# Softplus sums on GpSimd, one wide Square per scan slot, dt and B products in one row pair, and new engine orders, in a state-space, attention and FFN kernel

**Trace summary.** The page is one execution under the profiler, slowest core; times in us unless marked ns, Lnnn a source line. Parts: engine busy times, 40 slices in busy tenths (PEclk is TensorE's granted clock), DMA queues, the critical chain, the costliest instruction groups (busy, mean ns, idle before and its releaser), DMA issues. The chain is left out here.

```text
span 2387.1 us, 40867 instructions
## 1 busy us (share of the span) xinstructions
PE 2074.3 (87%) x12844; PEld 1296.4 (54%) x12844; DVE 2055.3 (86%) x3876; ACT 1893.9 (79%) x3800; POOL 1210.0 (51%) x1804
## 2 busy tenths in 40 slices
PE   2448898998989899898989989898998989889887
PEld 1115556464655646465565646556564656646574
DVE  7988998979889897989989798998979899897734
ACT  5779887897978789797878979787897978867453
POOL 7114454545545454554546455454645555464744
PEclk8669899999999999999999999999999999999999
DMA  3542422323132232313223232322223132221000
GB/s 84 134 113 54 107 56 66 83 60 92 47 105 56 70 79 63 89 47 104 56 71 79 65 87 50 102 56 75 75 66 85 52 100 56 70 70 34 5 6 12
DMA packets 104452, 165.98 MB, mean 70 GB/s; under 512 B 15459, under 2 KB 34095, under 8 KB 104239
## 3 DMA queue, kind: packets, MB, share of 16 engines
q1 hardware_dynamic: 104238, 163.37, 25.7%
HBM read 146.55 MB, written 16.78 MB: 68 GB/s over the span
## 5 line engine op out<-in xcount | busy, mean ns | idle before, releaser
L1399 DVE TENSOR_TENSOR_SCAN scan_bufs<-scan_bufs,inp_bank 128x512 f32<-128x512 f32 x512 | 617.8, 1207 | 4.9 <-ACT scan_bufs L794 4.4
L1108 PE MATMUL bank<-w_gu,f_xqT 128*128 128x512 f32 x1024 | 496.6, 630 | 36.3 <-ACT f_xqT L857 35.1
L787 ACT ACTIVATE scan_bufs<-scan_bufs,a_rows 128x512 f32<-128x512 f32 x512 | 371.5, 725 | 54.8 <-DMA scan_bufs<-dt_copy 54.5
L1123 PE MATMUL bank<-w_dn,f_hqT 128*128 128x256 f32 x1536 | 357.9, 383 | 8.6 <-ACT f_hqT L857 8.6
L1108 PEld LDWEIGHTS bank<-w_gu,f_xqT 128*128 128x128 f32 x1024 | 201.1, 202 | 269.1 <-issue 265.0
L1409 DVE TENSOR_TENSOR scan_bufs<-scan_bufs,c_bank 128x512 f32<-128x512 f32 x512 | 343.1, 670 | 1.2
L794 ACT ACTIVATE scan_bufs<-scan_bufs 128x512 f32<-128x512 f32 x512 | 323.6, 632 | 3.9
L1123 PEld LDWEIGHTS bank<-w_dn,f_hqT 128*128 128x128 f32 x1536 | 284.3, 190 | 77.3 <-issue 26.0
L688 POOL TENSOR_TENSOR f_h<-f_h,f_h_scale 128x704 f32<-128x704 f32 x128 | 178.1, 1391 | 283.8 <-DVE f_h L1274 283.8
L710 POOL TENSOR_SCALAR_AFFINE_SELECT masked_scores<-masked_scores 128x512 f32<-128x512 f32 x256 | 168.8, 685 | 217.1 <-ACT masked_scores L857 216.8
L699 POOL TENSOR_TENSOR f_h<-f_h,f_h_lean 128x704 f32<-128x704 f32 x128 | 216.1, 1688 | 122.2 <-DVE f_h L1460 113.1
(11 more groups left out here) (196 smaller groups left out, 4408.3 us busy)
## 6 DMA issues: line engine op xcount, KB each, us to landing
scan_bufs<-dt_copy SPq DMA_DIRECT2D x512, 256.0 KB, 4.1
xp<-L_attn_a_x SPq DMA_DIRECT2D x16, 512.0 KB, 4.1
dt_copy<-dt SPq DMA_DIRECT2D x32, 256.0 KB, 2.8
out<-x SPq DMA_DIRECT2D x64, 128.0 KB, 3.5
w_attn<-L_attn_b_W_attn SPq DMA_DIRECT2D x1, 768.0 KB, 4.9
masked_scores<-L_ffn_w_gate SPq DMA_DIRECT2D x1, 704.0 KB
masked_scores<-L_ffn_w_up SPq DMA_DIRECT2D x1, 704.0 KB
f_h<-L_ffn_w_down SPq DMA_DIRECT2D x2, 352.0 KB, 11.1
```

What stands on the lines that cost most here:

```text
L787: nc.scalar.activation(half, half, ACT.Exp, scale=a_rows[:, c, at:at + 1]).then_inc(root_ready, 1)
L1108: last = nc.tensor.matmul(to[:, :], f.xqT[:, k, :], w_gu[:, k, g, lo:hi], start=(k == 0), stop=(k == DH - 1))
L1123: last = nc.tensor.matmul(to[:, 0:D], f.hqT[:, k, :], w_dn[:, k, :], start=(k == 0), stop=(k == FK - 1))
L1399: nc.vector.tensor_tensor_scan(half, half, inp[:, :], 0.0, ALU.mult, ALU.add)\
```

**Old kernel.**

| what | value |
|---|---|
| time, median of 3 runs | 2393.36 us (2391.63 to 2760.46) |
| profiled execution, its own time | 2388.81 us |
| span of the profile | 2387.1 us |
| TensorE (PE) busy | 2074.3 us, 87% |
| VectorE (DVE) busy | 2055.3 us, 86% |
| ScalarE (ACT) busy | 1893.9 us, 79% |
| GpSimd (POOL) busy | 1210.0 us, 51% |
| granted TensorE clock, mean | 0.956 of full speed |
| DMA, mean | 70 GB/s |

**Task.**

```python
def attn_a(x, w_in, w_x, w_dt, b_dt, A_log, Dp):       # x: layernormed, D_STATE = 16, DT_RANK = 64
    x_in = x @ w_in
    dt_low, Bm, Cm = split(x_in @ w_x, [64, 80])
    dt = softplus(dt_low @ w_dt + b_dt) * (0.1 - 0.001) + 0.001
    A = -exp(A_log)
    def step(h, inp):
        dtt, ut, bt, ct = inp
        dA = dtt[:, :, None] * A
        h = exp(dA) * h + einsum('bdn,bn,bd->bn', dA, bt, ut)[:, None, :]
        y = einsum('bdn,bn->bd', h, ct) + Dp * ut
        return h, y
    return scan(step, 0, (dt, x_in, Bm, Cm))            # over the 512 tokens

def ffn(x, w_gate, w_up, w_down):                       # F = 704, fp4_linear rounds x and w by blocks of 16
    return fp4_linear(silu(fp4_linear(x, w_gate)) * fp4_linear(x, w_up), w_down)

def attn_b(x, ...):                                     # causal linear attention, 16 heads, elu + 1 features
    ...

x = x + attn_a(_layernorm(x), ...)
x = x + ffn(_layernorm(x), w_gate, w_up, w_down)
x = x + attn_b(_layernorm(x), ...)
x = x + ffn(_layernorm(x), w_gate, w_up, w_down)
```

**Change tried.** VectorE's step `sum` goes; relu and log are added on GpSimd (`log0`, `log1`), and the factor DT_SPAN moves from dt into the constants of the decay rates and of `a_rep`. Square takes both halves of a slot in one instruction and is a part of its own (Q, 16 to a batch). The products for dt, B and C use 64 rows each; the second half of dt stands right before B, on the other 64 rows. All places in the orders are new; batches 0, 1, 14 and 15 have shifts and gaps of their own, and the places of the first batch's and the weights' steps are given in beats.

```diff
-HEAD_BEAT = 0.6
+HEAD_BEAT = 1.0
...
-PARTS_AT = {"P": (0, 0, 1), "M": (32, 1, 32), "D": (32, 2, 16), ...}
+PARTS_AT = {"P": (0, 0, 1), "M": (32, 1, 32), "Q": (33, 2, 16), "D": (32, 2, 16), ...}
+GAPS = {(0, 'G'): -0.719, (1, 'P'): -95.189, (0, 'Y'): -0.888, ...}
+SHIFT = {0: {"pe": {("G", "sum"): -0.817, ("Y", "turn"): 2.986, ...}, ...}, 1: {...}, 14: {...}, 15: {...}}
...
-P_USES |= {"dt0": ("dt0", "act", "abs0"), "dt1": ("dt1", "act", "abs1"), "G": ("G", "dve", "inp")}
+P_USES |= {"dt0": ("dt0", "act", "abs0"), "dt1": ("B", "act", "abs1"), "G": ("G", "dve", "inp")}
...
-    at = start_of(engine, part, step, t)
-    if b == NB - 1 and part in LAST_AT:
-        first, gap = LAST_AT[part]
-        at += first - PARTS_AT[part][0] + t * (gap - PARTS_AT[part][1])
-        at += LAST_SHIFT.get(engine, {}).get((part, step), 0.0)
+    at = start_of(engine, part, step, t) + t * GAPS.get((b, part), 0.0)
+    at += SHIFT.get(b, {}).get(engine, {}).get((part, step), 0.0)
...
-                                   minus_half[:, 0:1].unsqueeze(2).broadcast_to([P, DH, NS]), ALU.mult)\
+                                   half_span[:, :].unsqueeze(2).broadcast_to([P, DH, NS]), ALU.mult)\
...
+                elif step in ("log0", "log1"):
+                    h = int(step[-1])
+                    wait_drained(pool, "P", b, 0, f"dt{h}")
+                    pool.wait_ge(p_ln_ready[h], upto(b, 1, 0))
+                    pool.tensor_tensor(sp_pos[h][:, :], sp_pos[h][:, :], dt[:, h, :], ALU.add)\
+                        .then_inc(p_log_ready[h], 1)
...
-            def square(b, m):
-
-                n, h = divmod(m, DH)
-                half = bar[slot_of(b, n)[0]][:, h, :]
-                act.wait_ge(root_ready, upto(b, HALVES, m))
-                nc.scalar.activation(half, half, ACT.Square).then_inc(bar_ready, 1)
+            def square(b, n):
+
+                both = bar[slot_of(b, n)[0]].rearrange("p h t -> p (h t)")
+                act.wait_ge(root_ready, upto(b, HALVES, DH * n + 1))
+                nc.scalar.activation(both, both, ACT.Square).then_inc(bar_ready, 1)
...
-                    nc.scalar.activation(sp_pos[h][:, :], src[:, :], ACT.Relu, bias=b_dt_span[:, h:h + 1],
-                                         scale=DT_SPAN).then_inc(done, 1)
+                    nc.scalar.activation(sp_pos[h][:, :], src[:, :], ACT.Relu, bias=b_dt[:, h:h + 1])\
+                        .then_inc(done, 1)
...
-                    last = nc.tensor.matmul(to[:, :], sel_bc[:, 0, :], low[:, :], start=True, stop=True)
-                elif step in ("dt0", "dt1"):
-                    h = int(step[-1])
+                    beside, beside_done = take("P", b, 0, "dt1", ["low"])
+                    nc.tensor.matmul(beside[:, :], w_dt[0:RANK, P:2 * P], low[0:RANK, :], start=True, stop=True)\
+                        .then_inc(beside_done, 1)
+                    last = nc.tensor.matmul(to[:, :], sel_bc[RANK:P, 0, :], low[RANK:P, :], start=True, stop=True)
+                elif step == "dt0":
                     to, done = take("P", b, 0, step, ["low"])
-                    last = nc.tensor.matmul(to[:, :], w_dt[:, h * P:(h + 1) * P], low[:, :],
-                                            start=True, stop=True)
+                    last = nc.tensor.matmul(to[:, :], w_dt[0:RANK, 0:P], low[0:RANK, :], start=True, stop=True)
...
-                elif step in ("sum0", "sum1"):
+                elif step in ("dt0", "dt1"):
 
                     h = int(step[-1])
                     dve.wait_ge(p_soft_ready, upto(b, DH, h))
-                    nc.vector.scalar_tensor_tensor(dt[:, h, :], sp_exp[h], DT_MIN / DT_SPAN - 1.0, dt[:, h, :],
-                                                   ALU.add, ALU.add).then_inc(p_sum_ready, 1)
-                elif step in ("dt0", "dt1"):
-
-                    h = int(step[-1])
-                    dve.wait_ge(p_sum_ready, upto(b, DH, h))
-                    wait_drained(dve, "P", b, 0, f"dt{h}")
-                    nc.vector.scalar_tensor_tensor(dt[:, h, :], dt[:, h, :], DT_SPAN, sp_pos[h][:, :],
-                                                   ALU.mult, ALU.add).then_inc(p_dt_ready, 1)
+                    dve.wait_ge(p_log_ready[h], upto(b, 1, 0))
+                    nc.vector.scalar_tensor_tensor(dt[:, h, :], sp_exp[h], DT_MIN / DT_SPAN - 1.0, sp_pos[h][:, :],
+                                                   ALU.add, ALU.add).then_inc(p_dt_ready, 1)
...
-                dve.wait_ge(bar_ready, upto(b, HALVES, m))
+                dve.wait_ge(bar_ready, upto(b, NS, n))
```

More of the change, by code:

```diff
@@ L35 @@
 HALVES = NS * DH
-N_SETUP_POOL = 33
+N_SETUP_POOL = 34
 PIECES = 8
 TURNS = PIECES + 4
-HEAD_BEAT = 0.6
-def pieces(step, first, gap, which):
-    return [(first + gap * n, "W", i, step) for n, i in enumerate(which)]
+HEAD_BEAT = 1.0
 HEAD = {
[L48 to L64, removed]
[5 rows of a table removed]
[L70 to L75, removed]
-}
@@ L80 @@
-PARTS_AT = {"P": (0, 0, 1), "M": (32, 1, 32), "D": (32, 2, 16), "G": (32, 4, 8), "S": (48.95, 16, 2), "Y": (65.0, 1, 2), "R1": (66, 3, 4), "R2": (95.7, 7, 4)}
-LAST_AT = {"R1": (66, 3), "R2": (94.7, 4)}
-LAST_SHIFT = {
[6 rows of a table removed]
-    },
-    "dve": {
[10 rows of a table removed]
-    },
-    "act": {
[7 rows of a table removed]
-    },
-    "pool": {
[5 rows of a table removed]
-    },
-    "sp": {
-        ("R2", "down"): 9.347,
+    "sp": [
+        (38.977, "P", 0, "load"), (-70.85, "P", 0, "keep0"), (-46.269, "P", 0, "keep1"),
+    ],
+    "dve": [
[17 rows of a table added]
+    ],
+    "pool": [
[8 rows of a table added]
+    ],
+    "act": [
[13 rows of a table added]
+    ],
[7 rows of a table added]
+    ],
+}
@@ new lines @@
+PARTS_AT = {"P": (0, 0, 1), "M": (32, 1, 32), "Q": (33, 2, 16), "D": (32, 2, 16), "G": (32, 4, 8), "S": (48.95, 16, 2), "Y": (65.0, 1, 2), "R1": (66, 3, 4), "R2": (95.7, 7, 4)}
+GAPS = {(0, 'G'): -0.719, (1, 'P'): -95.189, (0, 'Y'): -0.888, (1, 'G'): -0.177, (0, 'R1'): 0.017, (1, 'Y'): -0.631, (0, 'R2'): -0.033, (1, 'R1'): 0.006, (1, 'R2'): -0.02, (14, 'P'): -26.45, (14, 'G'): -0.188, (15, 'P'): 34.798, (14, 'Y'): 5.89, (15, 'G'): -0.218, (14, 'R1'): 0.06, (15, 'Y'): 0.184, (14, 'R2'): -0.013, (15, 'R1'): -0.063, (15, 'R2'): 0.067, (0, 'M'): -0.001, (0, 'S'): 7.215, (1, 'M'): 0.004, (1, 'S'): -1.217, (14, 'M'): -0.008, (14, 'S'): -1.903, (15, 'M'): -0.001, (15, 'S'): -1.618, (0, 'Q'): -0.008, (1, 'Q'): 0.049, (14, 'Q'): 0.007, (15, 'Q'): -0.02, (0, 'D'): 2.318, (1, 'D'): -0.717, (14, 'D'): 0.011, (15, 'D'): -0.006}
@@ new lines @@
+SHIFT = {
[7 rows of a table added]
+        },
+        "dve": {
[11 rows of a table added]
+        },
+        "act": {
[8 rows of a table added]
+        },
+        "pool": {
[5 rows of a table added]
+        },
+        "sp": {
+            ("D", "spread"): -63.56, ("R2", "down"): 0.319,
+        },
+    },
[9 rows of a table added]
+        },
+        "dve": {
[13 rows of a table added]
+        },
+        "act": {
[14 rows of a table added]
+        },
+        "pool": {
[6 rows of a table added]
+        },
+        "sp": {
+            ("P", "load"): -40.098, ("P", "keep0"): -25.206, ("D", "spread"): 1.648, ("P", "keep1"): 0.187,
+            ("R2", "down"): 0.607,
+        },
+    },
[9 rows of a table added]
+        },
+        "dve": {
[13 rows of a table added]
+        },
+        "act": {
[14 rows of a table added]
+        },
+        "pool": {
[6 rows of a table added]
+        },
+        "sp": {
+            ("P", "load"): 0.398, ("P", "keep0"): -0.472, ("D", "spread"): -0.487, ("P", "keep1"): 0.259,
+            ("R2", "down"): 25.632,
+        },
+    },
[9 rows of a table added]
+        },
+        "dve": {
[13 rows of a table added]
+        },
+        "act": {
[14 rows of a table added]
+        },
+        "pool": {
[6 rows of a table added]
+        },
+        "sp": {
+            ("P", "load"): 1.08, ("P", "keep0"): 0.14, ("D", "spread"): 0.012, ("P", "keep1"): 0.397,
+            ("R2", "down"): 29.373,
+        },
@@ L128 @@
     "sp": {
-        ("P", "load"): -24.91, ("P", "keep0"): 0.981, ("P", "keep1"): 5.167, ("D", "spread"): -29.206,
-        ("R2", "down"): -1.737,
+        ("P", "load"): -24.224, ("P", "keep0"): 3.132, ("P", "keep1"): 6.265, ("D", "spread"): -28.484,
+        ("R2", "down"): -1.047,
     },
     "pe": {
[7 rows of a table removed]
[7 rows of a table added]
     },
     "act": {
[14 rows of a table removed]
[14 rows of a table added]
     },
     "dve": {
[13 rows of a table removed]
[13 rows of a table added]
     },
     "pool": {
[5 rows of a table removed]
[6 rows of a table added]
     },
@@ L302, in build @@
         evenodd = sb("evenodd", [P, 2])
-        one_col, minus_one, eps_col = (sb(n, [P, 1]) for n in ("one_col", "minus_one", "eps_col"))
+        one_col, minus_one, eps_col, half_span = (sb(n, [P, 1]) for n in ("one_col", "minus_one", "eps_col", "half_span"))
         warm = sb("warm", [P, 1])
@@ L309, in build @@
```

(43 more changed lines are left out.)

**Effect.** Change in run time: -3.1%.

The changed kernel takes 2318.47 us (median of 4 runs, 2316.7 to 2323.44) against 2394.11 us before; the ratio is 0.9693, 95% interval 0.9681 to 0.9706. It is faster by 75.6 us.

The account below looks back on a forecast made before the run. The prediction took no single engine as full, the rest being waits between engines in fixed orders; 1.3 to 2.5 us per batch, 30 us in all, plus 20 for the ends, gave about 50 us off: 2342 us, range 2288 to 2388.

Parts of the forecast that it names:

- The two passes taken from VectorE: Each batch: VectorE loses two 128x512 passes of 670 ns, 1.34 us per batch, said to lie on the path.
- the sum: Whole kernel: 30 us plus 20 us, about 50 us off, so 2342 us.
- ScalarE's saving: Each batch: 16 wide Squares instead of 32, 3.6 us less of ScalarE, said to lie mostly off the path.
- The new places matter only at the ends: Head and tail: the new places add something there, together about 15 us, entered as 20 in the total.
- In the head a finished product waits behind a weight piece: Head: ScalarE stands 8.14 us at a weight piece; the new order puts the waiting product's chain first, perhaps 8 us.
- The tail gives some microseconds: Last 67 us: TensorE busy only 47.39 and VectorE 31.58, so some microseconds can go.
- The sizes of the operations: Each batch: wide Square estimated at 1.04 us, GpSimd sum about 1.2 us, overlapped B product saving 1.1 us.
- The second dt product and B: TensorE, each batch: 1.1 us goes if the two overlap fully, said to lie on the path.

**Why the number was right and its reasons mostly wrong.**

The change makes the kernel faster by 75.6 us (2394.11 to 2318.47 us), and the main cause is the new order of steps on the engines, not the work that was taken off. With all new operations but the orders of before, the kernel took 2397.55 us, 3 us more than before; with the new orders and all old operations it took 2333.41 us. The orders alone thus give 60.8 us, and the operations another 15 us, but only in the new orders. The forecast was 2342 us, range 2288 to 2388: the direction was right, the gain of about 50 us too small, and the cause was put in the wrong place. Below, a scan is one of the 32 of a batch, counted from 0, and an undisturbed batch one of the many in the middle that take the same time: 139.0 us before, 136.3 to 136.4 with the new orders and old operations, 135.5 to 135.6 in the changed kernel.

- *The two passes taken from VectorE, 1.34 us per batch, lie on the path.* Wrong, and the step that carried the sum. With the sums put back on VectorE alone the kernel took 2324.23 us and a batch 136.23 us against 136.11 on the mean; an undisturbed batch took the same 135.5 to 135.6 us. VectorE is busy for 122.6 of 135.6 us, but it stands waiting for ScalarE and TensorE at set points of each batch, and the two passes go into that waiting.
- *ScalarE's saving lies mostly off the path.* Mostly it does, yet of the operations it is the one that counts, and the sum had it at nothing. The wide Squares save 3.4 us of ScalarE per batch (32 of 638 ns for 16 of 1063). With the half Squares put back alone the kernel took 2330.49 us, 12 us more than the changed one; an undisturbed batch took 136.4 us for 135.6, the mean batch 136.38 for 136.11. ScalarE's mean share of 79% hides a stretch of each batch in which it has no idle time: before, from scan 19 to scan 21 of a batch, it was busy for 10.37 of 10.37 us while VectorE was idle for 3.1, nearly all of it in waits for ScalarE.
- *The new places matter only at the ends, some 20 us.* Wrong: they carried the steady part too, 2.6 of the 3.4 us that an undisturbed batch lost. In the kernel before, 4.04 us of softplus' steps for the next batch lay in ScalarE's full stretch. The new order has part of them done ahead of it, 1.94 us are left, and the stretch takes 8.00 us. With ScalarE's steps of the preparation of a batch (its softplus among them) put back to their old places, and nothing else, 3.67 us of softplus lay in the stretch, it took 10.33 us again, a batch 140.1 us on the mean and the kernel 2371.7 us. So these places are needed for the gain; which of these steps matters most was not tested. They do not make the gain alone: with the new operations in the old order the kernel took 2397.55 us, and with the preparation's steps of all engines then moved to their new places the stretch shrank to 7.84 us but the kernel took 2444.68 us, because time was lost elsewhere, 3.3 us of it between scans 13 and 14. An order works as a whole.
- *In the head a finished product waits behind a weight piece at which ScalarE stands for 8.14 us; the new order puts that chain first, worth 8 us.* Wrong. That wait is gone, but ScalarE's first Exp of the scans starts at 73.51 us, where it was 66.53: its dt had landed at 64.6, but the decay rates came from GpSimd only at 70.5, and ScalarE then still stood at a piece of the down weights, for which it waited 12.10 us. So the first scan starts 4.0 us later (78.2 for 74.2 us). The first two batches then take 12.7 us less, so that the third begins 8.7 us earlier (256.4 for 265.1 us): about 8 us came, but by another way. With the new orders and old operations the third batch began at 265.1 us, no earlier than before, in a profiled execution that took 8 us more than that kernel's median. The timeline of ScalarE in the new head:

```profile
73.01 0.60 ACT L965 ACTIVATE w_dn<-bank 128x512 f32<-128x512 f32 x1 [12.10 <-PE bank L1189]
73.51 0.71 ACT L981 ACTIVATE scan_bufs<-scan_bufs,a_rows 128x512 f32<-128x512 f32 x1
```

- *The tail gives some microseconds.* Right in kind, too small: it is 16.1 us shorter (185.3 to 169.2), about as much with the new orders and old operations (169.0) and not at all with the new operations in the old orders (186.5). TensorE's idle time in it fell from 32.4 to 17.9 us at nearly the same work (152.87 and 151.29 us busy).
- *The sizes of the operations.* Right. A wide Square takes 1.063 us where 1.04 was estimated, and a GpSimd sum 1.279 us where 1.2 was. The second dt product and B ran side by side, though that saved 0.85 us and not 1.1. Nor does it lie on the path, as was said: with the half Squares back alone an undisturbed batch took 136.3 to 136.4 us, and with the sums back on VectorE and the two products apart as well it took the same.

That the forecast came near all the same is luck. The operations were credited with 30 us and gave about 15. The ends were credited with about 15 in the text and 20 in the sum, and the profiled execution of the new orders with old operations has 20 there, 16 of them in the tail. The steady part of the orders, 27 us by that execution ((138.96 - 136.70) x 12), was not in the sum at all; it more than made up for what the operations lacked.

The Trainium skill, page "Perfetto Trace Analysis", section "Identifying Performance Opportunities", says that the most-contended engine is the one with the highest occupancy, and that it may change between regimes of a kernel. This trace bears out the second half, with regimes of 10 us inside each batch, and not the first as a guide over the whole kernel: by mean occupancy VectorE (86%) stands before ScalarE (79%), yet relieving VectorE gave nothing that shows in a batch, and relieving ScalarE 0.8 us of an undisturbed one.

**What to carry to other kernels.**

In a kernel whose engines follow fixed orders, look for the stretch of a period in which one engine has no idle time and the others wait, and ask what stands in its queue there that could stand earlier. Price a removed instruction by putting it into the place where it stood, not by the engine's mean share: an engine that is 90% busy may still have its idle time just where the instruction was. And a set of places is one piece: test an order together with the operations, since half of a good order can be slower than the whole of a bad one.

**What the runs showed of the hardware.**

A rounding pass of VectorE and a GpSimd instruction slow each other when they overlap. The second pass of the rounding, 128x704 from two SBUF tensors, took 886 ns on the mean before and 1115 ns after, as the groups from 600 to 1160 us show, before and then after (the first pass went the other way, from 976 to 886 ns):

```profile
L1274 DVE SCALAR_TENSOR_TENSOR f_h<-f_h_abs,f_h_lean 128x704 f32<-128x704 bf16 x33 | 29.2, 886 | 0.9
```

```profile
L1468 DVE SCALAR_TENSOR_TENSOR f_h<-f_h_abs,f_h_lean 128x704 f32<-128x704 bf16 x34 | 37.9, 1115 | 0.1
```

Sorted by overlap over the whole trace after, the second passes with no GpSimd instruction of over 1 us beside them took 884 ns (85 of them) and the others 1371 ns (43); GpSimd's scaling of the same tile took 1391 ns with no rounding pass beside it (112 of them) and 1873 ns with one (16). The new order brings more second passes beside such an instruction (43, where it was 17 before), and the kernel is faster in spite of it. The Trainium skill, page "SBUF — State Buffer", section "SBUF: two separate sides", calls the port pair that VectorE and GpSimd share "an exclusive lock, not a bandwidth split", taken by a VectorE instruction with two SBUF inputs when GpSimd reads SBUF. The trace agrees with such a wait for the other's instruction: the longest rounding passes, 1776 ns, began when the GpSimd instruction beside them had 1.02 to 1.03 us left, and are 0.89 us over the lone one; those of 1.48 us began with 0.73 us left and are 0.60 us over it.

Two products of 64 rows on different halves of the array do run at the same time in fp32. The timeline of TensorE, before (B, then dt's second half) and after (both):

```profile
1022.37 1.13 PE L1037 MATMUL bank<-low,sel_bc 128*128 128x512 f32 x2
1023.33 1.02 PE L1041 MATMUL bank<-low,w_dt 128*128 128x512 f32 x2
```

```profile
1000.68 0.69 PE L1233 MATMUL bank<-low,w_dt 64*128 64x512 f32 x1
1000.68 0.69 PE L1235 MATMUL bank<-low,sel_bc 64*128 64x512 f32 x1
1001.21 0.59 PE L1233 MATMUL bank<-low,w_dt 64*128 64x512 f32 x1
1001.22 0.59 PE L1235 MATMUL bank<-low,sel_bc 64*128 64x512 f32 x1
```

The pair takes 1.13 us from first start to last end where the two took 1.98.
